# Graph attention in two layers on one core: attention weights normalised before the products, features projected by head up front, one accumulator bank

## What was changed

The denominators of the rows are turned into logarithms (an estimate from the bits of the float, and two corrections with an exponential), stored to DRAM and broadcast back as rows; the depth that is clamped is now counted from the row's level plus that logarithm, so that the exponential gives a normalised weight. The features are projected by all three heads ahead of time (`gat_product`, 16 products of 384 columns, each copied to SBUF by ScalarE), all 16 in front of the first block's sums. The 48 products of a chunk all add to one bank with these projected features; ScalarE's copy `support` takes the place of `divide` and of "s". The products that spread the levels of later chunks over the partitions (the uses "L") are gone, and the cell's uses take turns in two banks. In the loop one head (in the first chunk two) is clamped by VectorE and the others by ScalarE. ScalarE takes eight row sums of the adjacency during the first cell and six in the first chunk, two between. The scores' projection at the front becomes four products of 512 columns and four transposes; the ring has eight slots in the first pass's first half; the last layer norm's moments are taken in three groups.

```diff
--- before.py
+++ after.py
+FRONT = 16
+CELLS = NC * HEADS
+CELL_LAG = 3
 LOOKAHEAD = 2
-CELL_LAG = 2
+EARLY_TILES = [4, 5, 6, 7, 0, 1, 2, 3]
+SUMS_AT = {10: 1, 11: 4, 12: 7, 13: 9, 14: 11, 15: 13}
...
-    uses = [(0, "W", 4), (1, "L0", 8), (1, "L1", 9), (1, "L2", 10)]
+    uses = [(0, "W", 4)]
     for c in range(NC - 1):
         first = NB * (c + 1)
         if c:
             uses.append((c - 1, "Tproj", first))
-        uses.append((c, "nH", first + 1))
-        uses += [(c, "s", first + 3), (c, "nR", first + 5), (c, "nI", first + 6), (c, "nZ", first + 7)]
-        if c + 2 < NC:
-            uses += [(c + 2, f"L{h}", first + 8 + h) for h in range(HEADS)]
-        uses.append((c, "Ttotal", first + 12))
+        uses += [(c, "nH", first + 1), (c, "nR", first + 2), (c, "nI", first + 3), (c, "nZ", first + 4),
+                 (c, "Ttotal", first + 10)]
     return uses
...
+CELL_BANKS = [2, 7]
+CONV_BANKS = [3, 4, 5, 6]
...
-def acc_bank(c, h):
-    return HEADS * (c % 2) + h
+GROUPS = [(0, 8), (8, 12), (12, 16)]
+VECTOR_TILES = 2
+def acc_bank(c):
+    return c % 2
...
+def clamp_heads(b):
+    if b < NB:
+        return HEADS - 1
+    return 1
...
+        gat_x = at(9216, NB * per_block // TPC).rearrange("p (b h f) -> p b h f", b=NB, h=HEADS)
...
             for dst, src in prep_loads:
                 sp.dma_start(dst, src).then_inc(S["prep_in"], 16)
...
+            sp.dma_start(xT[:, :], t["xT"]).then_inc(S["xT_in"], 16)
+            sp.dma_start(gatW[:, :, :], t["gat_W"].rearrange("h k f -> k h f")).then_inc(S["gat_in"], 16)
             sp.dma_start(offdiag[:, :], t["offdiag"]).then_inc(S["offdiag_in"], 16)
             load(0, t["adjT"][0:P, :])
...
-            with sp.Fori(1, NB // RING) as it:
-                for k in range(RING):
-                    sp.wait_ge(S["mask_mm_done"], RING * it - RING + k + 1)
-                    load(k, t["adjT"][bass.ds(it * (RING * P) + k * P, P), :])
...
+            for jb in range(3, NB):
+                if jb >= SLOTS:
+                    sp.wait_ge(S["mask_mm_done"], jb - SLOTS + 1 if jb < SLOTS + RING else jb - RING + 1)
+                load(row_slot(jb), t["adjT"][jb * P:(jb + 1) * P, :])
...
+            def gat_rows(j):
+                act.wait_ge(S["gat_mm"], j + 1)
+                bank = ps[:, 7 * (j % 2) if j < FRONT else j % 2, 0:HEADS * P]
+                nc.scalar.activation(gat_x[:, j, :, :].rearrange("p h f -> p (h f)"), bank, ACT.Copy).then_inc(S["gat_out"], 1)
+            act.wait_ge(S["u_mm"], 1)
+            nc.scalar.activation(u_rows, ps[:, 5, :], ACT.Copy).then_inc(S["u_out"], 1)
+            for j in range(FRONT):
+                gat_rows(j)
...
                 def other_depths(b):
                     c, j = block_of(b)
-                    if b == 0:
-                        act.wait_ge(S["row_level"], HEADS)
-                    elif j == 0:
-                        act.wait_ge(S["bank_read"], cell_index(c, "L2") + 1)
+                    if j == 0:
+                        act.wait_ge(lse_in[c % 2], 16 * (c // 2 + 1))
                     need(act, S["block_done"], b - ESLOT + 1)
-                    for h in range(vector_heads(j), HEADS):
-                        last = nc.scalar.activation(weights[:, j % ESLOT, h, :], max_row[:, c % 2, h, :], ACT.Relu,
-                                                    bias=depth_col[:, HEADS * j + h:HEADS * j + h + 1])
+                    for h in range(clamp_heads(b), HEADS):
+                        column = HEADS * position(j) + h
+                        last = nc.scalar.activation(weights[:, j % ESLOT, h, :], lse_row[:, c % 2, h, :], ACT.Relu,
+                                                    bias=row_depth[:, column:column + 1])
                     last.then_inc(S["other_depth"], 1)
                 def block_exp(b):
                     act.wait_ge(S["depth"], b + 1)
                     act.wait_ge(S["other_depth"], b + 1)
                     nc.scalar.activation(weights[:, b % ESLOT, :, :], weights[:, b % ESLOT, :, :], ACT.Exp,
-                                         bias=top_bias[:, 0:1], scale=-1.0).then_inc(S["exp_block"], 1)
-                def first_levels():
-                    for h in range(HEADS):
-                        act.wait_ge(S["level_mm"], h + 1)
-                        nc.scalar.activation(max_row[:, 0, h, :], ps[:, h, :], ACT.Copy).then_inc(S["row_level"], 1)
+                                         scale=-1.0).then_inc(S["exp_block"], 1)
+                def log_exp(n):
+                    act.wait_ge(S["log_step"], 3 if n == 0 else 7)
+                    nc.scalar.activation(exp_cols[:, :], log_cols[:, :], ACT.Exp, scale=-1.0).then_inc(S["log_exp"], 1)
+                def lse_rows():
+                    act.wait_ge(S["lse_mm"], 1)
+                    nc.scalar.activation(lse_out, lse_psum, ACT.Copy).then_inc(S["lse_ready"], 1)
+                def support(c):
+                    act.wait_ge(S["block_done"], NB * (c + 1))
+                    if c:
+                        act.wait_ge(S["cell_mm"], cell_index(c - 1, "nZ") + 1)
+                    nc.scalar.activation(sup, ps[:, acc_bank(c), :], ACT.Copy, scale=1.0 / HEADS).then_inc(S["acc_read"], 1)
...
                 edge_candidate(0)
-                for i in range(RING):
-                    sums_tile(i)
+                sums_tile(8)
                 edge_out(1)
-                first_levels()
+                log_exp(0)
+                log_exp(1)
+                edge_candidate(1)
+                lse_rows()
+                edge_out(2)
+                edge_candidate(2)
+                edge_out(3)
+                edge_candidate(3)
+                for j in range(FRONT, NB):
+                    gat_rows(j)
+                sums_tile(9)
                 other_depths(0)
                 other_depths(1)
                 block_exp(0)
-                edge_candidate(1)
-                edge_out(2)
-                block_exp(1)
-                edge_candidate(2)
-                edge_out(3)
-                sums_tile(4)
-                edge_candidate(3)
-                sums_tile(5)
                 act.wait_ge(S["edge_vec"], EDGE_OPS * NC)
                 for b in range(NB * NC):
                     c, j = block_of(b)
-                    if 0 < b < NB * NC - 1:
+                    if b + 1 < NB * NC:
                         block_exp(b + 1)
-                    if c < 2 and j % 3 == 2:
-                        sums_tile(6 + 5 * c + j // 3)
                     if b + LOOKAHEAD < NB * NC:
                         other_depths(b + LOOKAHEAD)
+                    if c and j == 1:
+                        support(c - 1)
                     for k, name, at in CELL_AT:
                         if at + CELL_LAG == b and name[0] != "T":
                             cell_read(k, name)
-                    if c > 1 and j == 1:
+                    for i, at in SUMS_AT.items():
+                        if at == b:
+                            sums_tile(i)
+                    if c > 1 and j == 2:
                         scaled_bias(c - 2)
-                    if c and j == 10:
+                    if c and j == 9:
                         candidate(c - 1)
...
                 def depths(b):
                     c, j = block_of(b)
-                    if b == 0:
-                        dve.wait_ge(S["row_level"], HEADS)
-                    elif j == 0:
-                        dve.wait_ge(S["bank_read"], cell_index(c, "L2") + 1)
+                    if j == 0:
+                        dve.wait_ge(lse_in[c % 2], 16 * (c // 2 + 1))
                     need(dve, S["block_done"], b - ESLOT + 1)
-                    for h in range(vector_heads(j)):
-                        last = V.tensor_scalar(weights[:, j % ESLOT, h, :], max_row[:, c % 2, h, :],
-                                               depth_col[:, HEADS * j + h:HEADS * j + h + 1], 0.0, ALU.add, ALU.max)
+                    for h in range(clamp_heads(b)):
+                        column = HEADS * position(j) + h
+                        last = V.tensor_scalar(weights[:, j % ESLOT, h, :], lse_row[:, c % 2, h, :],
+                                               row_depth[:, column:column + 1], 0.0, ALU.add, ALU.max)
                     last.then_inc(S["depth"], 1)
...
-                def divide(c):
-                    dve.wait_ge(S["rden_in"], 16 * (c + 1))
-                    for h in range(HEADS):
-                        if h < HEADS - 1:
-                            dve.wait_ge(S["acc_done"], (HEADS - 1) * c + h + 1)
-                        else:
-                            dve.wait_ge(S["block_done"], NB * c + NB)
-                        V.tensor_tensor(rden_row[:, h, :], ps[:, acc_bank(c, h), :], rden_row[:, h, :],
-                                        ALU.mult).then_inc(S["acc_read"], 1)
-                def invert():
+                def log_guess():
                     dve.wait_ge(S["den_mm"], 1)
```

(180 more changed lines are left out.)

521 lines of the change are left out of this document (299 added, 222 removed).

## The program it belongs to

```python
# N = 2048 nodes, 128 features, 3 heads; x (2048, 128), adj (2048, 2048), float32
def _gat_head(h, node_adj, edge_adj, W, a):
    hW = h @ W
    hp = (node_adj > 0).astype(hW.dtype) @ hW
    hm = (node_adj < 0).astype(hW.dtype) @ hW
    e_plus = leaky_relu(concatenate([hp, hm], axis=1) @ a, ALPHA)[:, 0]
    e_minus = leaky_relu(concatenate([hm, hp], axis=1) @ a, ALPHA)[:, 0]
    att = jnp.where(edge_adj > 0, e_plus[None, :], NEG_INF)
    att = jnp.where(edge_adj < 0, e_minus[None, :], att)
    att = jax.nn.softmax(att, axis=1)
    return att * edge_adj @ hW

# both adjacencies are adj without its diagonal
node_support = node_adj_norm @ h
edge_output = _gru_cell(node_support, h, edge_Wih, edge_Whh, edge_bih, edge_bhh)
edge_support = sum of _gat_head(h, ..., gat_W[i], gat_a[i]) over the 3 heads / 3
node_output = _gru_cell(edge_support, h, node_Wih, node_Whh, node_bih, node_bhh)
x = _layernorm(x + diag(adj)[:, None] * (edge_output + node_output))
# second layer: r = (adj + I).sum(1) ** -0.5
x = _layernorm(x + r[:, None] * ((adj + I) @ (r[:, None] * (x @ W.T + b))))
```

## Baseline

| | us |
|---|---|
| median of 3 runs | 434.8 (431.7 to 435.0) |
| the profiled execution, its own time | 432.17 |
| its span | 430.4 |

### One profiled run, no edit

The page is one execution under the profiler, slowest core; times in us unless marked ns, Lnnn a source line. Parts: engine busy times, 40 slices in busy tenths (PEclk is TensorE's granted clock), DMA queues, the critical chain, the costliest instruction groups (busy, mean ns, idle before and its releaser), DMA issues.

```text
span 430.4 us, 3748 instructions
## 1 busy us (share of the span) xinstructions
PE 388.9 (90%) x1239; PEld 170.9 (40%) x1239; DVE 274.5 (64%) x517; ACT 268.4 (62%) x308; POOL 28.4 (7%) x33
## 2 busy tenths in 40 slices
PE   2999999999973997999999879998799999999990
PEld 2633333644421432444334334433344444445440
DVE  0544441153389887797779988789994586435256
ACT  1365554036886999999998877767975542221015
POOL 1000001000000004000000400002100002001012
PEclk9999999899997998999999989999999999999997
DMA  7979889913706764555223474220222237734003
GB/s 271 373 277 321 303 325 373 415 59 116 279 0 231 264 202 161 195 195 196 86 85 99 184 305 171 97 65 35 97 73 99 97 98 318 268 109 185 0 0 98
DMA packets 22509, 76.63 MB, mean 178 GB/s; under 512 B 2610, under 2 KB 6854, under 8 KB 16082
## 3 DMA queue, kind: packets, MB, share of 16 engines
q1 hardware_dynamic: 21578, 75.87, 48.6%
q10 hardware_dynamic: 904, 0.44, 0.4%
HBM read 75.24 MB, written 1.07 MB: 177 GB/s over the span
## 4 chain that ended last, share of the span: by engine, by line
PE 62%; DVE 18%; ACT 14%; issue 4%; DMA 1%; SPq 0%; POOLq 0%; POOL 0%; DVEq 0%; ACTq 0%
PE ps L1700 17%; PE ps L1745 13%; PE ps L1589 11%; ACT arena L715 7%; DVE arena L1228 6%; ACT arena L708 4%; PE ps L1613 4%; DVE arena L1214 3%; PE ps L1671 2%; PE ps L1716 2%; PE ps L1714 2%; ACT arena L686 2%; PE ps L1720 2%; PE ps L1579 2%; DMA xT<-in_xT 1%
## 5 line engine op out<-in xcount | busy, mean ns | idle before, releaser
L1700 PE MATMUL ps<-arena,x_nat 128*128 128x512 f32 x384 | 177.4, 608 | 13.0 <-DVE arena L1228 11.2
L1228 DVE TENSOR_TENSOR arena<-arena,ring 128x1536 f32<-128x1536 f32 x64 | 112.4, 1756 | 12.3 <-ACT arena L715 12.0
L1700 PEld LDWEIGHTS ps<-arena,x_nat 128*128 128x128 f32 x384 | 72.5, 194 | 105.7 <-issue 85.4
L715 ACT ACTIVATE arena<-arena,top_bias 128x1536 f32<-128x1536 f32 x64 | 100.6, 1571 | 15.0 <-DVE arena L1214 12.5
L708 ACT ACTIVATE arena<-arena,depth_col 128x512 f32<-128x512 f32 x88 | 60.1, 710 | 15.2 <-PE ps L1700 14.7
L1214 DVE TENSOR_SCALAR arena<-arena,depth_col 128x512 f32<-128x512 f32 x104 | 47.3, 488 | 26.3 <-PE ps L1700 24.5
L1745 PE MATMUL ps<-ring,supT 128*128 128x512 f32 x128 | 57.9, 592 | 0.0
L1589 PE MATMUL ps<-ring,x_nat 128*128 128x512 f32 x96 | 48.0, 638 | 0.0
L640 ACT ACTIVATE arena<-ring 128x2048 fp8e4<-128x2048 f32 x16 | 30.4, 1909 | 26.8 <-DVE ring L1005 23.2
L1745 PEld LDWEIGHTS ps<-ring,supT 128*128 128x128 f32 x128 | 23.9, 190 | 28.2 <-issue 28.2
L1008 DVE TENSOR_SCALAR arena<-ring 128x2048 bf16<-128x2048 f32 x16 | 19.6, 1226 | 19.8 <-PE ps L1599 19.7
(11 more groups left out here) (141 smaller groups left out, 304.2 us busy)
## 6 DMA issues: line engine op xcount, KB each, us to landing
ring<-in_adjT SPq DMA_DIRECT2D x48, 1024.0 KB, 5.1
ring<-in_adj SPq DMA_DIRECT2D x16, 1024.0 KB, 6.9
arena<-rden_rows SPq DMA_DIRECT2D x4, 768.0 KB, 4.0
xT<-in_xT SPq DMA_DIRECT2D x1, 1024.0 KB, 5.7
arena<-in_diag_row SPq DMA_DIRECT2D x1, 1024.0 KB, 6.9
out<-arena SPq DMA_DIRECT2D x3, 256.0 KB, 2.3
out<-arena SPq DMA_DIRECT2D x2, 128.0 KB, 1.9
arena<-in_gat_WT SPq DMA_DIRECT2D x1, 192.0 KB, 2.3
```

What stands on the lines that cost most here:

```text
L715: nc.scalar.activation(weights[:, b % ESLOT, :, :], weights[:, b % ESLOT, :, :], ACT.Exp, bias=top_bias[:, 0:1], scale=-1.0).then_inc(S["e ...
L1228: V.tensor_tensor(weights[:, e, :, :], weights[:, e, :, :], adj_block.unsqueeze(1).broadcast_to([P, HEADS, BANK]), ALU.mult).then_inc(S["w ...
L1700: last = mm(ps[:, acc_bank(c, h), :], x_nat[:, j, :], weights[:, j % ESLOT, h, :], start=j == 0, stop=j == NB - 1, skip_group_check=True)
```

## Timing with the edit

| | before | after |
|---|---|---|
| median, us | 433.4 (431.7 to 435.0, 4 runs) | 416.5 (414.7 to 417.8, 4 runs) |
| span of the profiled execution, us | 430.4 | 416.0 |

The account below looks back on a forecast made before the run. TensorE was to bound first pass, last chunk and tail, VectorE or ScalarE the rest of the loop, ScalarE after the change. Terms +3 - 2.5 + 3 - 8 - 1 - 5 - 2.5 = -13 us gave 421.5 us, between 411 and 431.

Parts of the forecast that it names:

- VectorE as the bound of the second and third chunks: Loop, second and third chunks: VectorE's lighter clamps and missing divisions shorten the blocks, giving 8 us over 32 blocks.
- the forecast's reading: Kernel before: VectorE bounds chunks two and three, so with one head projected only the last chunk and tail gain, 3.4 us.
- ScalarE as the new bound: Loop, after the change: ScalarE rises to 1.57 + 2 x 0.71, with cell reads about 3.3 us a block, and becomes the bound.
- The forecast pace: Second and third chunks: 3.35 us a block against 3.6 before, over 32 blocks.
- The first chunk: Loop's first chunk: gives only 1 us, because ScalarE still carries row sums.
- The front and the middle: Before the loop: first pass ends 3 us later, column scores return 2 to 3, the middle costs plus 3.
- The last chunk and the tail: TensorE's stretches: each loses a projection of 2.58 us, the last chunk also some stalls behind VectorE; 5 and 2.5 us.

## Afterwards

### Why the prediction was right on the time and wrong on the engine

**The time.** 421.5 us was forecast, 411 to 431; 416.5 was measured, against 433.4 before. The direction and the range held. One step of the argument failed, and several terms were mis-sized, in both directions: 8 us were forecast for the second and third chunks and 5.9 measured, 1 for the first and 4.1 measured. That the sum came as near as it did is in part luck.

**The main cause is work taken from TensorE.** The projection of each chunk's sums by the three heads, three float32 products of 512 columns, left TensorE four times: 10.3 us. Put back as bare work into the changed kernel, with nothing else, it took the kernel from 416.5 to 426.3 us, 9.8 of the 17 us gained, and the chain of waits then runs through all four groups. Over the whole kernel TensorE's busy time fell by 12.6 us, from 388.9 to 376.3, of the 14.4 us that the profiled span lost, and its idle time stayed near 40 us; that is a net, in which the new feature projections stand with 13.3 us. The chain gives TensorE about 60% of the span in both kernels.

**The step that failed: VectorE as the bound of the second and third chunks.** The forecast took VectorE's lighter clamps and the missing divisions as the gain there, 8 us, and gave the projections that leave TensorE no part in it; 5.9 us were measured (114.4 to 108.5). In the changed kernel the old share of the clamps (VectorE takes two heads of three, in every third block one) gives 416.1 us and the divisions' work 416.3 us: no difference, though VectorE is busy for 9.3 and 6.9 us more (with the clamps ScalarE is busy for 14.6 less at the same time). With both back as well as the projections and the old form of the exponential, the kernel takes 427.1 us, 0.8 more than with the projections alone. With the projections alone back the two chunks take 111.9 us, 3.4 of the 5.9. The forecast had 2.5 us of VectorE a block from its lines, let the node cell's work fill the rest of the measured 3.55 us, and took the filled period for a cause. An engine whose work nearly fills the period need not set it. In these two chunks of the kernel before (us from to, length, then the busy us of PE, PEld, DVE, ACT and POOL, the granted clock, the DMA share and GB/s) TensorE is busy for 106.5 of 114.4 us, VectorE for 100.1 and ScalarE for 97.8:

```profile
183.60:238.70 55.10, 52.09 (x122) 21.50 (x121) 47.89 (x71) 52.57 (x58) 2.28 (x1) 1.00 0.37 129
238.70:298.00 59.30, 54.41 (x131) 23.43 (x130) 52.23 (x88) 45.25 (x52) 5.62 (x6) 0.97 0.41 155
```

In the kernel before itself the question is not settled: with two of the three heads' projections left out it ran 5.1 us faster, which may be 2.5 to 6.9, where TensorE as the bound everywhere asks 6.9 and the forecast's reading 3.4.

**ScalarE as the new bound: half right.** With the old share of the clamps ScalarE is busy for 14.6 us less, and the second to fourth chunks are 4.6 us shorter in one trace, the first 2.7 us longer. So in that trace ScalarE's extra clamps cost something in the later chunks, and the move spares a part of it in the first. ScalarE's share of the chain of waits rose from 14% to 21% and VectorE's fell from 18% to 9%, which is the way the forecast gave. The forecast pace, 3.35 us a block, came out at 3.39 (108.5 us over 32 blocks), from 3.58 before, but ScalarE is not the one bound: 10.3 us of TensorE's work are paid for nearly in full. What also stops the changed kernel in the second and third chunks is VectorE's node cell: its six operations stand ahead of a weighing, and TensorE runs dry, 3.66 us ahead of 219.5 us and 3.65 ahead of 274.8. The timeline of that place (start us, us, engine, line) and the windows around it (PE busy, PEld, DVE, ACT, POOL, the granted clock as a share, DMA share, GB/s):

```profile
219.52 2.92 PE L1895 MATMUL ps<-arena 128*128 128x512 f32 x3 [3.66 <-DVE arena L1350]
```

```profile
216.00:218.00 2.00, 0.00 (x0) 0.00 (x0) 1.86 (x4) 0.02 (x1) 0.00 (x0) 0.97 0.74 307
218.00:220.00 2.00, 0.48 (x1) 0.48 (x2) 2.00 (x3) 0.10 (x1) 0.00 (x0) 0.50 0.00 0
220.00:222.00 2.00, 2.00 (x3) 0.69 (x3) 2.00 (x3) 2.00 (x3) 0.00 (x0) 0.50 0.00 0
222.00:224.00 2.00, 2.00 (x4) 0.72 (x3) 1.59 (x1) 1.91 (x2) 0.00 (x0) 0.50 0.00 0
```

TensorE is empty, and after it the granted clock is 0.50, the lower level of 1.2 GHz: six instructions that take 2.58 us elsewhere take 5.41 us. With all the old work back and the node cell's steps at their old, later blocks, TensorE waits only 1.75 us at this place, the six take 2.84 us, and the kernel took 424.8 us where it takes 427.1 with the new order.

**The first chunk: mis-sized.** 1 us less was forecast, 4.1 measured (47.7 to 43.6 us from block 1 to 16). The exponential lost its bias operand and went from 1575 to 1483 ns, which the forecast did not see; ScalarE, the fullest engine of that chunk before (busy for 46.7 of 47.7 us), also lost the three copies of spread levels and some clamping. With the old clamps alone back the stretch took 46.3 us, and with the bias operand and the rest of the old work as well 47.8 us. The Trainium skill, in "ScalarE: Activation LUTs", section "What ACT_TABLE_LOAD costs", says that each operand that is read through a pointer, as this bias was, adds about 93 ns; the traces here show 92.

**The front and the middle: the sum fair, the parts not.** The forecast was plus 3.5 us up to the loop; measured 2.0. The sixteen feature projections took 13.1 us where 10.4 were forecast: the first two took 2.80 us, and for the others its weight loads waited for ScalarE's copies, 5.4 us in all. The score projections, with 1.93 us and 0.6 for their transposes, were below the 3 to 4 forecast. The first pass ended 4.9 us later (3 forecast), and 4.7 of it were gone by the edge cell's first gates (2.5 forecast): 2.9 us through cheaper column scores (3.66 to 0.81 us), and 1.8 us, which the forecast did not have, because eight instructions behind them took 3.52 us instead of 5.33, at a granted clock of 1.00 instead of 0.50. The row logarithms and their trip through DRAM then cost 1.7 us (3 forecast). With only two of the feature projections in front, the first pass ended only 4.2 us earlier, since TensorE then waited 3.6 us for VectorE ahead of the first block and the instructions behind the wait took 1.8 us longer at the lower clock; the fourteen products and their copies delayed the first weights by 5.1 us, and the kernel took 422.0 us, 5.5 more. The placement in front is the better one of these two.

**The last chunk and the tail: the mechanism right, the last chunk over-sized.** Each was to lose a projection of TensorE, and the last chunk some waits for VectorE besides. 5 and 2.5 us were forecast; 3.8 and 2.7 measured, and the projections put back cost 2.0 and 2.5 us there.

**What stays open.** With the clamps, divisions, projections and bias all back, the kernel takes 427.1 us, and 6.4 us of the gain remain. The parts do not simply add up either: of the 5.9 us that the second and third chunks had gained, the projections alone bring back 3.4 and everything together 1.1, while the old clamps alone make these chunks 3.7 us shorter. The node cell's old order gives 424.8, so it is not the cause. The level spreads' work gave 1.4 us and the wait for a shared bank 1.3 us, both inside the noise, and neither edit brought back the wait that stood there before: for the shared bank TensorE waited 5.2 us before (2.85 in the third chunk, 2.33 in the fourth) and 0.2 us in the run, for ScalarE's copies of the levels 3.7 us before and 1.3 us in the run. With everything back the third chunk is still 4.1 us shorter than before and the fourth 2.3, which would fit the waits for the bank; that they are the rest of the gain is not shown. The row sums of the second chunk, the three accumulator banks and the length of the start were not tried apart.

### What to carry to other kernels

When several engines each fill most of a loop's period, adding up one engine's pieces to the period proves nothing: add work to one engine at a time and see whose microsecond comes out at the end. Here TensorE's products, put back into the changed kernel, were paid for nearly one for one (9.8 us for 10.3), VectorE's multiplications not at all (6.9 us of work). A part moved out of a full stretch gains only if its old place was full without it and its new place is really empty, for all engines that handle it: product, copy and what waits behind the copy. And work that is put back does not put back the waits that came with it: read from the trace whether they are there before calling a cause refuted.

### What the runs showed of the hardware that was not expected

An ACTIVATE with its bias in a tile took 92 ns longer than one without, at 1536 columns (1575 against 1483 ns). And TensorE's stalls can cost more than their length: after 3.66 us without work, the granted clock was 0.50 for more than 4 us, and 2.58 us of products took 5.41. The same wait need not have the same price: after 2.33 us without work at the same place of the program the granted clock stayed at 1.00 in the kernel before, and fell to 0.50 in the kernel before with one head projected, where 5.15 us of products took 6.85. The clock also fell where TensorE never idled: in the kernel before, 32 float32 instructions of six columns filled 3.66 us, the granted clock was 0.50 from 80 to 82 us, and the next eight instructions took 5.33 us instead of 3.52.
